# One product whose result is unused, ahead of the second image's product behind the third norm

## The diff under test

One matmul of 128 x 128 by 128 x 512 in float32 is put in front of the first piece of z0a of image 1, ahead of its wait for the gelu. It reads `total`, a scratch tile that the attention left behind, and writes the bank that z0a then starts afresh, so its result is never read.

```diff
             def z_product(i, ct, hf, piece, bank):
+                if (i, ct, hf, piece) == (1, 0, 0, 0):
+                    pe.matmul(ps[:, bank, :], total[:, 0:P], total[:, :], start=True, stop=True)
                 if ct == 0 and piece == 0:
                     pe.wait_ge(g2_ok.sem, g2_ok(i, CT * (hf + 1)))
                 ins = half(hf, piece, [wo2[:, kt, ct * P:(ct + 1) * P] for kt in range(CT)], channel_tiles(o2[i]), bank)
```

## The program it belongs to

```python
    out = group_norm(out, norm2_w, norm2_b)              # the "third norm": 16 groups
    out = jax.nn.gelu(out, approximate=False)
    out = jnp.einsum('bchw,oc->bohw', out, out_w) + out_b[None, :, None, None]
    x = xn + out
    ...
    out = _sep_upfirdn(x + bias, upf, UP, 1, UP_PAD)     # 12 taps, to twice the width and height
    out = jax.nn.leaky_relu(out, NEG_SLOPE) * FLRELU_SCALE
    out = _sep_upfirdn(out, down_filter, 1, DOWN, DOWN_PAD)
```

## The kernel as it stood

| | us |
|---|---|
| time, median of 3 runs (lowest to highest) | 492.44 (492.01 to 551.64) |
| the profiled execution's own time | 491.45 |
| its span, slowest core (all cores) | 489.6 (487.3 to 489.6) |
| TensorE busy in the span | 463.3 (95%) |
| VectorE busy | 324.9 (66%) |
| ScalarE busy | 236.3 (48%) |
| GpSimd busy | 247.4 (51%) |
| TensorE's mean granted clock, slowest core | 0.969 of full speed |

### Profiler output for the unedited kernel

One profiled execution on the slowest core, in us unless ns is written; L12 is line 12 of the kernel. 1 busy time (PEld: TensorE's weight loads), 2 busy tenths in 40 slices (PEclk: granted clock), 3 DMA queues, 4 the chain that ended last, 5 costly groups with the idle time before them and its releaser, 6 DMA issues.

```text
span 489.6 us, 7871 instructions; the slowest of 8 cores (487.3 to 489.6 us)
## 1 busy us (share of the span) xinstructions
PE 463.3 (95%) x3101; PEld 236.4 (48%) x3101; DVE 324.9 (66%) x576; ACT 236.3 (48%) x419; POOL 247.4 (51%) x127
## 2 busy tenths in 40 slices
PE   7979889999999999999999999999999899998895
PEld 3544555644444535544444555554465344773231
DVE  0458749786888977677768867787303498842584
ACT  1211221354446665565654565557886606555232
POOL 6000023087839969859789479699599100000000
PEclk9979788999999999999999999999999999999798
DMA  5900055450000006400224000000000000100012
GB/s 129 276 4 1 3 135 145 110 130 0 1 3 0 2 1 163 96 1 2 59 70 113 17 1 1 3 1 1 1 1 1 1 0 2 43 1 0 0 44 87
DMA packets 10837, 20.21 MB, mean 41 GB/s; under 512 B 2544, under 2 KB 3568, under 8 KB 10800
## 3 DMA queue, kind: packets, MB, share of 16 engines
q1 hardware_dynamic: 9696, 17.65, 14.0%
q0 software_dynamic: 528, 1.18, 0.9%
q10 hardware_dynamic: 576, 0.87, 0.8%
HBM read 4.95 MB, written 2.10 MB: 14 GB/s over the span
## 4 chain that ended last, share of the span: by engine, by line
PE 70%; issue 11%; DVE 11%; ACT 3%; SPq 2%; DMA 2%; POOL 0%; POOLq 0%; DVEq 0%; ACTq 0%
PE ps L1314 16%; PE ps L1338 15%; PE ps L1387 14%; PE ps L1362 11%; PE ps L1308 5%; DVE mxh L901 4%; SPq L568 2%; DMA stream<-in_x 2%; PE ps L1638 2%; DVE st L781 1%; PE ps L1593 1%; PE ps L1627 1%; ACT xn L1215 1%; PE ps L1397 1%; PE ps L1520 1%
## 5 line engine op out<-in xcount | busy, mean ns | idle before, releaser
L688 POOL TENSOR_TENSOR acc<-acc,prob 128x1024 f32<-128x1024 f32 x81 | 190.0, 2388 | 4.8 <-ACT prob L1161 3.2
L1161 ACT ACTIVATE prob<-ps 128x512 f32<-128x512 f32 x256 | 142.2, 595 | 102.1 <-PE ps L1338 100.0
L901 DVE TENSOR_REDUCE mxh<-ps 128x1 f32<-128x512 f32 x256 | 162.0, 681 | 42.2 <-PE ps L1362 41.3
L1338 PE MATMUL ps<-qs,ks 97*128 97x512 f32 x256 | 123.2, 490 | 1.2 <-ACT prob L1161 1.0
L1362 PE MATMUL ps<-ks,qs 96*128 96x512 f32 x256 | 102.6, 418 | 1.3 <-DMA ks<-lo 0.4
L1338 PEld LDWEIGHTS ps<-qs,ks 97*128 97x128 f32 x256 | 47.7, 188 | 73.7 <-ACT prob L1161 52.9
L1387 PE MATMUL ps<-prob,vo 128*32 128x512 f32 x512 | 74.9, 604 | 0.9 <-ACT prob L1161 0.9
L681 POOL TENSOR_TENSOR acc<-prob 128x1024 f32<-128x1024 f32 x16 | 37.8, 2373 | 61.2 <-ACT prob L1161 40.1
L697 POOL TENSOR_TENSOR rstd<-gve,minus_half 128x2 f32<-128x2 f32 x6 | 4.2, 698 | 121.4 <-DVE gve L811 121.4
L1362 PEld LDWEIGHTS ps<-ks,qs 96*128 96x128 f32 x256 | 49.4, 194 | 19.5 <-DVE mxh L901 7.9
L1314 PE MATMUL ps<-xn,wqk 128*128 128x512 f32 x64 | 34.1, 646 | 1.8 <-ACT xn L1215 1.8
(11 more groups left out here) (153 smaller groups left out, 488.2 us busy)
## 6 DMA issues: line engine op xcount, KB each, us to landing
ks<-hi SPq DMA_DIRECT2D x28, 128.0 KB, 2.3
qs<-hi SPq DMA_DIRECT2D x24, 128.0 KB, 2.3
stream<-in_x SPq DMA_DIRECT2D x4, 512.0 KB, 7.6
out<-xn SPq DMA_DIRECT2D x8, 256.0 KB, 2.1
ks<-lo SPq DMA_DIRECT2D x14, 128.0 KB, 2.3
qs<-lo SPq DMA_DIRECT2D x12, 128.0 KB, 2.3
wqk<-in_wqk SPq DMA_DIRECT2D x1, 512.0 KB, 7.5
wkv<-in_wkv SPq DMA_DIRECT2D x1, 512.0 KB, 8.3
```

Source lines behind the costliest of these rows:

```text
L688: pool.tensor_tensor(acc[:, total, :], acc[:, total, :], prob[:, now, heads, :], ALU.add)\
L901: dve.tensor_reduce(mxh[:, k, e:e + 1], ps[:, max_bank(b, at), :], AX_X, ALU.max, negate=True).then_inc(max_ok.sem, 1)
L1161: act.activation(prob[:, at % PROBS, h, :], ps[:, k % 2, :], ACT.Exp).then_inc(p_ok.sem, 1)
L1338: pe.matmul(ps[:, k % 2, :], ks[0:STACK + 1, (u // 2) * Q4 + head, s * P:(s + 1) * P], qs[0:STACK + 1, u, head, :], start=True, stop=True) ...
```

## A guess before measuring

The prediction took a latency chain, then TensorE, to bound the kernel where the change acts. Counting on half of z's 1.5 us clock loss, it summed 492.4 - 0.8 = 491.6 us, with a range of 490.6 to 492.7 us.

## Timing with the edit

New time over old: 0.9977, so close to no change.

The kernel with the change takes 491.62 us (median of 20 runs), the kernel before 492.85 us beside it. The ratio is 0.9977, with a 95% interval of 0.9967 to 0.9986: 1.1 us less (0.0023 x 492.85), between 0.7 and 1.6 us. The profiled execution took 491.72 us.

A forecast was written before the change was run, and what follows sets the result against it.

The forecast's parts named there:

- What bounds the kernel: From the sixteen short instructions through the 2.38 us gelu wait, a latency chain; from z, TensorE for some 25 us.
- z starts at half clock: At z's start: first 3.0 us at 1.2 GHz, sixteen instructions taking 8.61 instead of 7.10 us, a loss of 1.5 us.
- The product costs nothing: In the wait before z: two added instructions, about 0.9 us or 1.8 us at half clock, fit into 2.38 us.
- The fall can't be prevented but the return comes earlier: In the wait before z: clock returns up to 2.4 us earlier, worth 1.2 us, at most the whole 1.5 us.
- other cores may win nothing: At z on cores whose clock falls later or whose wait is longer: possibly no gain; the slowest core sets the time.
- Half of the 1.5 us is won: In z: half of the 1.5 us lost to half clock is counted on, taken as 0.8 us off 492.4 us.
- The other side: Before z on the slowest core: wait under 1.8 us, clock stays low, z delayed by some tenths, ending at 492.9 us.

## Review

### Why the prediction was right, and which term of it was off

The main cause of the gain is TensorE's granted clock in z, the second image's product behind the third norm. With the unused product in front of it z took 7.92 us in the mean of eight cores instead of 9.19, and nothing around z or behind it changed its length. The kernel got 1.1 us faster (ratio 0.9977, 0.9967 to 0.9986), to 491.62 us. Forecast were 491.6 us, from a gain of 0.8 us. That the time fits better than the gain is partly chance: the kernel before measured 492.85 us beside it, not the 492.44 us that the forecast started from.

- *What bounds the kernel: a latency chain up to z, then TensorE to the end, so that time won in z is won at the end.* Right. On every core of both kernels it took 4.44 to 4.48 us from the small matmul that averages the third norm's statistics over groups to z, and 20.57 or 20.58 us from the product behind z to TensorE's last instruction.
- *z starts at half clock, and this is all that can be won.* Right, and shown by experiment. Before, z started at a granted clock of 0.50 on all eight cores. With the added product cut to one column, hardly any busy time, it did so too, and from the average over groups to the end of z it took 13.66 us, against 13.63 us in the kernel before and 12.37 us with the change. The Trainium skill, page "TensorE: Matmul & The Clock Gate", Part 1, names two levels, 1.2 and 2.4 GHz; the stretches read around z that hold no transition all show 0.50 or 1.00, so the trace agrees.
- *The product costs nothing, since 1.8 us at half clock fit into the 2.38 us of waiting.* Right, with the product a little longer than the 0.9 and 1.8 us counted on. It took 1.12 or 1.13 us at full clock, up to 2.08 us at half clock, and 1.79 to 1.90 us where the clock came back while it ran. A wait of at least 0.34 us was left, and z started no later.
- *The fall can't be prevented but the return comes earlier, for up to 1.5 us; other cores may win nothing.* Right in kind on the core from which it was worked out: the clock returned while the product ran, and z's row went from 8.61 to 7.13 us. Its bound on the return, 2.4 us earlier and worth 1.2 us, was too low. The return moved from 3.0 us behind z's start to 0.8 us ahead of it, as the time at 0.50 shrank from 6.8 to 3.4 us, and the whole 1.5 us was won. On the eight cores there were three outcomes. On three the clock fell and was back before z, on one it never fell, and both sorts ran z in 7.06 or 7.07 us. On the other four it was low for a part of z all the same (8.69 to 8.90 us), three of them because it returned late and one because it fell inside z, after a wait of 1.99 us.
- *Half of the 1.5 us is won.* The term that was mis-sized. The loss of the slowest core was taken for that of all, and it was among the smallest: over eight cores z lost 1.4 to 3.0 us against the 7.06 us of full clock, 2.13 us in the mean. The change took away 1.27 us of that, a share of 0.6. The share was near, and the base was too small.
- *The other side: where the wait stays too idle for the clock and the product overruns it, it gives nothing and costs some tenths.* This did not happen with one product. With two in a row the overrun came without that price: z was pushed back by 0.14 to 0.37 us, yet the kernel was faster still, ratio 0.9954 (0.9934 to 0.9974), because the clock was back before z, or soon after z's start (the worst of six cores lost 0.3 us).

Where the busy time stands counts too. The product put into the earlier wait alone, ahead of the average over groups, kept the clock full there and gained nothing (13.70 us from the average to the end of z), as the clock then fell in the 3.05 us wait before z or at z's start. One product in each wait took 12.33 us by the same measure, with 11.5 us on some cores and 13.1 to 13.2 us on the others. Two in a row in front of z took 11.78 us.

### What to carry to other kernels

Where TensorE waits for a latency chain and then runs a stretch that sets the end, compare the first matmuls behind the wait with the same shape in mid-kernel. If they take twice as long, half the time spent at half clock is the most that unused matmuls in the wait can win. Of the placings tried here the best was right in front of the work, with no wait left behind them. Count the overrun against the clock won: here a delay of up to 0.37 us cost less than the clock gave back. Read every core for it, not only the slowest, since the same program lost 1.4 us on one core and 3.0 us on another.

### What the runs showed of the hardware

When the clock falls and returns differs from core to core under one program. With one product in each wait, two cores had the same waits and the same instructions to within 0.02 us, and z took 7.13 us on one and 8.77 us on the other. What decides between the two, no run here shows. The clock can also fall inside a busy stretch: on one core of the changed kernel it was 1.00 through a wait of 1.99 us, fell about 1 us into z, and stayed at 0.50 for 3.3 us of unbroken work. TensorE's idle time lay ahead of that fall and ended 1 us before it. Finally, a token instruction did not hold the clock: one column of a 128 x 128 float32 product took 0.38 us where the full product took 1.12, and z started at 0.50 all the same.
